# Attention: the next sequence's norm one tile per slot, queries, keys and values spread over slots; routed blocks: four row buffers, the sums loaded by ScalarE's queue

### What is the reference?

```python
h = encoder(x, ...)                                     # [8, 512, 256], six layers

# attention, 16 heads of 16, band of 32 tokens to each side
xn = layernorm(h)
q, k, v = xn @ Wq + bq, xn @ Wk + bk, xn @ Wv + bv      # in heads
scores = where(|i - j| <= 32, q @ k.T / sqrt(16), -inf)
h = h + (softmax(scores) @ v) @ Wo + bo

# experts: 16 routed (best 2 of 4 groups, then best 4 experts) and 2 shared
y = layernorm(h)
s = sigmoid(y @ w_gate.T)                               # top 4 of the allowed, weights sum to 1
routed = sum over the token's 4 experts of weight * (silu(y @ w1.T) * (y @ w3.T)) @ w2.T
h = h + routed + shared(y)
```

### What does the change do?

In attention, the norm of the next sequence (`x_shift` by VectorE, `x_norm` by ScalarE) is done one tile per slot at r = -8 to -5, behind ScalarE's other work of the slot, in place of all four tiles at r = -5. The first key half moves from r = -3 to r = -2, and the four values' products from r = -2, -1, 1, 3 to r = 0, 1, 2, 3; the waits follow. In the blocks' stage the rows have four buffers in place of three, placed in memory that attention has left, and all four are loaded ahead of the late experts' weights. The sums of attention are loaded on ScalarE's DMA queue, one sequence each four steps from step 10 on, in place of SyncE's queue, one each step from 12 on.

```diff
@@ -945,8 +945,8 @@
             self.all.append(ctx.enter_context(nc.semaphore("f_" + name)))
             return self.all[-1]
 
-        self.x_in, self.z_stored, self.back_in = ([sem(f"{n}{i}") for i in range(3)]
-                                                  for n in ("x_in", "z_stored", "back_in"))
+        self.x_in = [sem(f"x_in{i}") for i in range(4)]
+        self.z_stored, self.back_in = ([sem(f"{n}{i}") for i in range(3)] for n in ("z_stored", "back_in"))
         self.to_go_in, self.gone, self.acc_in, self.out_done = sem("to_go_in"), sem("gone"), sem("acc_in"), sem("out_done")
         self.sh_in, self.sh_hi_ready, self.sh_lo_ready = sem("sh_in"), sem("sh_hi_ready"), sem("sh_lo_ready")
         self.late_in, self.late_ready = sem("late_in"), sem("late_ready")
@@ -1253,7 +1253,7 @@
                 act_e.activation(kf[w % 2][:, c, :], ps_k[c][:, :], ACT.Identity, bias=bk[:, c:c + 1]).then_inc(k_ready, 1)
 
             def x_norm(w, i):
-                act_e.wait_ge(nb_ready, w)
+                act_e.wait_ge(nb_ready, 4 * w - 4 + i + 1)
                 wait(act_e, xT_ps, 2 * w)
                 act_e.activation(xn[:, i, :], x[w % 3][:, i, :], ACT.Identity, bias=nb[:, i:i + 1],
                                  scale=rs[:, i:i + 1]).then_inc(x_ready, 1)
@@ -1302,27 +1302,26 @@
                     if r in (6, 8, 10, 12):
                         oT_high(w, (r - 6) // 2)
                 for w, r in active(slot):
-                    if w > 0 and r == -5:
-                        for i in range(TT):
-                            x_norm(w, i)
                     if r == -4:
                         xT_high(w, 0)
                         xT_high(w, 1)
                     if r == -3:
                         query(w, 0)
+                    if r == -2:
                         key(w, 0)
-                    if r == -2:
-                        values(w, 0)
                         query(w, 1)
                     if r == -1:
                         key(w, 1)
-                        values(w, 1)
-                    if r in (1, 3):
-                        values(w, (r + 3) // 2)
+                    if r in range(TT):
+                        values(w, r)
                     if r in (11, 15):
                         yT_high(w, (r - 11) // 4)
                     if r in (13, 17):
                         gate_exp_of(w, (r - 13) // 4)
+
+                for w, r in active(slot):
+                    if w > 0 and r + 8 in range(TT):
+                        x_norm(w, r + 8)
                 if slot + 4 in range(EXPERTS):
                     w_high(slot + 4)
 
@@ -1351,12 +1350,12 @@
                 dve.wait_ge(mv_ready, n)
                 dve.tensor_tensor(ve[:, i:i + 1], mv[:, i, 1:2], ve[:, i:i + 1], ALU.add).then_inc(ve_ready, 1)
 
-            def x_shift(w):
-
-                dve.wait_ge(rs_ready, 4 * w)
+            def x_shift(w, i):
+
+                dve.wait_ge(rs_ready, 4 * w - 4 + i + 1)
                 dve.wait_ge(x_ready, 4 * w)
-                dve.scalar_tensor_tensor(out=nb[:, :], in0=mv[:, :, 0], scalar=-1.0, in1=rs[:, :], op0=ALU.mult,
-                                         op1=ALU.mult).then_inc(nb_ready, 1)
+                dve.scalar_tensor_tensor(out=nb[:, i:i + 1], in0=mv[:, i, 0:1], scalar=-1.0, in1=rs[:, i:i + 1],
+                                         op0=ALU.mult, op1=ALU.mult).then_inc(nb_ready, 1)
 
             def widen_bv():
                 dve.wait_ge(consts_in, 16 * 8)
@@ -1581,8 +1580,8 @@
                 if slot == -1:
                     sum_bias()
                 for w, r in active(slot):
-                    if w > 0 and r == -5:
-                        x_shift(w)
+                    if w > 0 and r + 8 in range(TT):
+                        x_shift(w, r + 8)
                     if r == -4:
                         xT_low(w, 0)
                         xT_low(w, 1)
@@ -1622,7 +1621,7 @@
                 elif which == 0:
                     pe.wait_ge(k_ready, 2 * w + 1)
                 elif c == 1:
-                    pe.wait_ge(v_ready, 4 * w + 1)
+                    pe.wait_ge(q_ready, 2 * w + 1)
                 if w == 0:
                     pe.wait_ge(attn_lo, which + 1)
                 (hi, lo), bank, done = ((wq, ps_q, q_ps), (wk, ps_k, k_ps))[which]
@@ -1632,7 +1631,7 @@
                 m.then_inc(done, 1)
 
             def values(w, n):
-                pe.wait_ge(*((q_ready, 2 * w + 1), (q_ready, 2 * w + 2), (k_ready, 2 * w + 2),
+                pe.wait_ge(*((k_ready, 2 * w + 2), (q_ready, 2 * w + 2), (v_ready, 4 * w + 1),
                              (v_ready, 4 * w + 2))[n])
                 if w == 0:
                     pe.wait_ge(attn_lo, 3)
@@ -1815,7 +1812,8 @@
         sh_lo = sb("sh_lo", [P, SHARED, 3 * D], F32R)
         to_go = [both.w1_raw[:, b, :].rearrange("p (t d) -> p t d", t=TT) for b in range(2)]
         to_go += [both.w2_raw[:, TT * b:TT * b + TT, :] for b in range(2)]
-        xb = [sb(f"xb{i}", [P, 2, D]) for i in range(3)]
+
+        xb = [buf[:, i:i + 2, :] for buf in (both.y, both.x) for i in (0, 2)]
         xT = [(sb(f"xT{i}_hi", [P, KD, 2 * P], F32R), sb(f"xT{i}_lo", [P, KD, 2 * P], F32R)) for i in range(2)]
         th, act_f = ([sb(f"{n}{i}", [P, 2, P]) for i in range(2)] for n in ("th", "act_f"))
         aT = [(sb(f"aT{i}_hi", [P, 2 * P], F32R), sb(f"aT{i}_lo", [P, 2 * P], F32R)) for i in range(2)]
@@ -1868,7 +1866,7 @@
         @block.sync
         def _(sp):
             def load_rows(n):
-                wait(sp, xT_ps, n - 2)
+                wait(sp, xT_ps, n - 3)
                 if n == PAIRS // SETS:
                     sp.wait_ge(gone, 16 * TILES * TOP)
                 if n < PAIRS:
@@ -1876,7 +1874,7 @@
                 else:
                     p = n - PAIRS
                     src = y_dram[p // 2, :, 2 * (p % 2):2 * (p % 2) + 2, :]
-                sp.dma_start(xb[n % 3][:, :, :], src).then_inc(x_in[n % 3], 16)
+                sp.dma_start(xb[n % 4], src).then_inc(x_in[n % 4], 16)
 
             def store_z(n):
                 sp.wait_ge(z_copied, n + 1)
@@ -1889,27 +1887,19 @@
                 sp.dma_start(out[p // 2, i * P:(i + 2) * P, :].rearrange("(t p) d -> p t d", p=P),
                              acc[:, 2 * p:2 * p + 2, :]).then_inc(out_done, 16)
 
-            load_rows(0)
+            for n in range(4):
+                load_rows(n)
             for e in range(LATE, EXPERTS):
                 load_expert(sp, ins, SHARED + e, late_raw[:, e - LATE, :], late_in)
-            load_rows(1)
-            load_rows(2)
             for b in range(SEQS):
                 sp.dma_start(to_go[b], y_dram[SEQS + b, :, :, :]).then_inc(to_go_in, 16)
             for e in range(SHARED):
                 load_expert(sp, ins, e, sh_raw[:, e, :], sh_in)
-            def load_sums(w):
-                if w == 0:
-                    sp.wait_ge(late_ready, 1)
-                    sp.wait_ge(sh_lo_ready, 1)
-                sp.dma_start(acc[:, TT * w:TT * w + TT, :], h_dram[w, :, :, :]).then_inc(acc_in, 16)
             for q in range(STEPS + 2):
-                if q + 3 < ROW_SETS:
-                    load_rows(q + 3)
+                if q + 4 < ROW_SETS:
+                    load_rows(q + 4)
                 if 0 <= q - 2 < PAIRS:
                     store_z(q - 2)
-                if q - 12 in range(BATCH):
-                    load_sums(q - 12)
             for p in range(SETS * TILES // 2):
                 store_out(p)
             sp.wait_ge(out_done, 16 * SETS * TILES // 2)
@@ -1956,9 +1946,18 @@
                 wait(act_e, z_stored[n % 3], 16 * (n // 3))
                 act_e.activation(zb[n % 3][:, :, :], ps_z[n % 2][:, :, :], ACT.Copy).then_inc(z_copied, 1)
 
+            def load_sums(w):
+
+                if w == 0:
+                    act_e.wait_ge(late_ready, 1)
+                    act_e.wait_ge(sh_lo_ready, 1)
+                act_e.dma_start(acc[:, TT * w:TT * w + TT, :], h_dram[w, :, :, :]).then_inc(acc_in, 16)
+
             for q in range(-1, STEPS + 2):
                 if q + 1 < STEPS and not shared_of(q + 1):
                     xT_high(rows_of(q + 1))
+                if q - 10 in range(0, 4 * BATCH, 4):
+                    load_sums((q - 10) // 4)
                 if 0 <= q < STEPS:
                     tanh(q)
                 if 0 <= q - 1 < STEPS:
@@ -2060,11 +2059,11 @@
                 return tuple(w[:, e, cols].rearrange("p e d -> p (e d)") for w in (w_hi, w_lo))
 
             def turn_rows(n):
-                pe.wait_ge(x_in[n % 3], 16 * (n // 3 + 1))
+                pe.wait_ge(x_in[n % 4], 16 * (n // 4 + 1))
                 wait(pe, xT_lo, n - 1)
                 for k in range(KD):
                     for i in range(2):
-                        m = pe.transpose(ps_x[n % 2][:, k, i * P:(i + 1) * P], xb[n % 3][:, i, k * P:(k + 1) * P],
+                        m = pe.transpose(ps_x[n % 2][:, k, i * P:(i + 1) * P], xb[n % 4][:, i, k * P:(k + 1) * P],
```

### What did one profiled run look like?

How to read it: one execution, slowest core, us unless ns; L and a number is a source line. 1 busy time by engine, 2 the same in 40 slices (tenths; PEclk the granted TensorE clock), 3 DMA queues, 4 the chain that set the end, 5 groups by cost and what they waited for, 6 DMA issues and landing times. The chain is left out here.

```text
span 2715.5 us, 57930 instructions
## 1 busy us (share of the span) xinstructions
PE 2482.1 (91%) x20168; PEld 2260.3 (83%) x20168; DVE 2047.0 (75%) x5262; ACT 1312.7 (48%) x2229; POOL 1445.3 (53%) x1326
## 2 busy tenths in 40 slices
PE   4999999999999999999999999968999878389997
PEld 3899989998999899998999899857777766389887
DVE  5777787778777877778777877746677776556878
ACT  2555555555555555555555555436444333256542
POOL 6555565567655655566655655543212246272645
PEclk8999999999999999999999999979999997699999
DMA  5110011101110111002100002021011013496854
GB/s 129 69 38 34 18 53 47 46 20 53 47 45 17 22 59 46 31 20 69 46 31 13 23 16 78 12 67 54 33 41 40 25 65 111 165 315 202 253 171 159
DMA packets 130735, 189.19 MB, mean 70 GB/s; under 512 B 13680, under 2 KB 105200, under 8 KB 130544
## 3 DMA queue, kind: packets, MB, share of 16 engines
q1 hardware_dynamic: 116720, 148.87, 16.3%
q0 software_dynamic: 13824, 37.77, 4.6%
HBM read 85.92 MB, written 74.97 MB: 59 GB/s over the span
## 5 line engine op out<-in xcount | busy, mean ns | idle before, releaser
L318 POOL TENSOR_TENSOR hid_lo<-hid,hid_hi 128x512 fp32r<-128x512 f32 x384 | 512.5, 1348 | 50.6 <-ACT hid_hi L413 49.8
L408 ACT ACTIVATE hid<-ps_hid,b 128x512 f32<-128x512 f32 x384 | 264.7, 689 | 424.3 <-PE ps_hid L36 335.7
L34 PE MATMUL ps_hid<-w_hi,hid_lo 128*128 128x256 f32 x1536 | 449.0, 292 | 3.6 <-POOL hid_lo L318 3.6
L35 PE MATMUL ps_hid<-w_lo,hid_hi 128*128 128x256 f32 x1536 | 436.4, 284 | 0.0
L36 PE MATMUL ps_hid<-w_hi,hid_hi 128*128 128x256 f32 x1536 | 435.7, 284 | 0.0
L340 POOL TENSOR_TENSOR rs<-ve,minus_half 128x1 f32<-128x1 f32 x192 | 130.6, 680 | 512.4 <-DVE ve L611 511.9
L34 PE MATMUL ps_hid<-h1T_hi,w_lo 128*128 128x512 f32 x768 | 307.1, 400 | 10.4 <-ACT hid L408 8.4
L34 PEld LDWEIGHTS ps_hid<-w_hi,hid_lo 128*128 128x128 f32 x1536 | 295.8, 193 | 15.3 <-issue 11.2
L35 PE MATMUL ps_hid<-h1T_lo,w_hi 128*128 128x512 f32 x768 | 302.7, 394 | 0.0
L36 PE MATMUL ps_hid<-h1T_hi,w_hi 128*128 128x512 f32 x768 | 301.3, 392 | 0.0
L35 PEld LDWEIGHTS ps_hid<-w_lo,hid_hi 128*128 128x128 f32 x1536 | 296.0, 193 | 0.0
(11 more groups left out here) (292 smaller groups left out, 7068.8 us busy)
## 6 DMA issues: line engine op xcount, KB each, us to landing
hraw<-state SPq DMA_DIRECT2D x48, 512.0 KB, 3.0
sorted_x<-zeros SPq DMA_DIRECT2D x20, 1024.0 KB, 5.5
f_xb<-sorted_x SPq DMA_DIRECT2D x80, 256.0 KB, 4.2
sorted_z<-f_zb SPq DMA_DIRECT2D x80, 256.0 KB, 3.5
w_raw<-in_w SPq DMA_DIRECT2D x12, 1024.0 KB, 10.1
w_raw<-in_moe SPq DMA_DIRECT2D x48, 128.0 KB, 2.3
y_dram<-a_y SPq DMA_DIRECT2D x8, 512.0 KB
w_raw<-y_dram SPq DMA_DIRECT2D x8, 512.0 KB, 6.3
```

The costliest lines, as they stand in the source:

```text
L34: pe.matmul(out, a[1], b[0], start=first, stop=False)
L35: pe.matmul(out, a[0], b[1], start=False, stop=False)
L318: pool.tensor_tensor(hid_lo[:, f, :], hid[f % 2][:, :], hid_hi[:, f, :].bitcast(F32), ALU.subtract).then_inc(hid_lo_ready, 1)
L408: act.activation(hid[f % 2][:, :], ps_hid[f % 2][:, :], ACT.Relu, bias=b1[:, f:f + 1]).then_inc(hid_ready, 1)
```

### How fast was the old version?

| | |
|---|---|
| time, median of 3 runs | 2716.16 us (2714.78 to 2725.0) |
| the profiled execution: its own time | 2717.54 us |
| its span in the trace | 2715.5 us |
| TensorE busy | 2482.1 us (91%) |
| VectorE busy | 2047.0 us (75%) |
| GpSimd busy | 1445.3 us (53%) |
| ScalarE busy | 1312.7 us (48%) |
| mean granted clock of TensorE | 0.963 |

### What was predicted before the run?

The prediction took TensorE to bound both changed stages, with only its idle time to win. From 2716 us it took 5 us for attention and 5 us for the blocks, giving 2706; it predicted 2705 us, 8 times in 10 between 2692 and 2716.

### Faster or slower?

New time over old: 0.9917, so faster.

The kernel with the change takes 2695.84 us (2694.28 to 2698.04, 4 runs) against 2717.15 us (2714.78 to 2725.0) before: a ratio of 0.9917 with a 95% interval of 0.9896 to 0.9939, faster by 21 us. The profiled execution has a span of 2696.1 us against 2715.5 us before.

What follows compares the result with a forecast made beforehand.

Steps and rivals of the forecast that it cites:

- TensorE bounds both stages, and only its idle time can be won: Attention and blocks' stages: TensorE is the limit in both, so a gain can come only from its idle time.
- The waits for the transposed scores fall by 13 of 30.5 us: Attention: TensorE waits 30.5 us in 24 places for ScalarE's copy of the transposed scores; 13 us of it won.
- A new wait for the key's bank, 1.0 us in each of eight sequences, 8 us: Attention, slot r == -2: TensorE waits for the key's eviction from the shared PSUM bank, 1.0 us per sequence, 8 us lost.
- Attention: 5 us won: Attention stage in all: 13 us won on the copies of transposed scores, 8 us lost to the key's bank.
- the pieces of the prediction: Attention, queries, keys and values moved: two waits shorter by 0.5 us each, one new wait of 1 us; ratio 0.9995.
- The blocks: 7 us won in the steps and 2 lost ahead of the first product, 5 in all: Blocks' stage: fourth buffer and spread sums win 7 us of row waits; row loads ahead of late experts' weights lose 2.
- The way to a slower time: Bank wait costs 2 us per sequence, evened slots win only 5 us, sums delay ScalarE's tanh: 2722 us; slower had 0.05.

### Why was the prediction right in its direction and wrong in its size?

The prediction was 2705 us (its sum 2706), 11 us less than before, half from attention and half from the blocks. Measured were 2695.84 us, 21 us less. The time lies in the range given (2692 to 2716), but the gain was nearly twice the forecast, and a gain of over 0.5%, as it came, had been given the smaller chance, 0.38.

**The main cause.** TensorE stands idle for less time, since it waits less for ScalarE and VectorE in attention and for rows in the blocks' stage. Between the two profiled executions its idle time in the whole span fell from 233.4 to 215.6 us, 17.8 us of the 19.4 that separate them. With only attention changed the kernel took 2704.46 us against 2718.76 (ratio 0.9949); with only the blocks' stage changed 2709.75 (0.9973): 14 and 9 us. In attention TensorE's waits for ScalarE's copies of the transposed scores fell from 32.5 to 17.7 us in the kernel with attention alone, and its idle time from 73.6 to 62.1 us; in the blocks' stage its 9.5 us of waits for rows behind the first product went to none. A higher clock in attention adds a smaller part (below).

**TensorE bounds both stages, and only its idle time can be won: right, but not all.** Busy time stayed in the whole change (2482.1 and 2480.5 us), but with only the norm moved it was 2475.0 us, by a higher clock for the same work, and the sum had no term for the clock.

**The waits for the transposed scores fall by 13 of 30.5 us: right.** They fell by 14.0 us (from 32.5, counted from the first scores on). Piece by piece it went as read from the evictions' lengths: 2.63 us behind the four norms became 1.16, and 1.26 us behind a key and a value eviction 0.77, while the slot that gained a norm beside a value eviction got 0.67.

**A new wait for the key's bank, 1.0 us in each of eight sequences, 8 us: right in mechanism, somewhat too high.** It is there as 6.1 us in seven sequences, 0.8 to 1.1 us each. But it was also taken for a plain loss. With the first key half put back beside the query, the 6.1 us of waits went and the kernel took 2697.98 us, ratio 0.993 against 0.9917 for the whole change: no gain that can be measured. TensorE's idle time in attention was 56.1 us against 63.0, but it ran more time at its lower clock (57.8 us against 37.4). Why the clock fell more often there is not shown.

**Attention: 5 us won. This is the step that failed; it was 14.** The sum had one wait to win and one to pay, the same in each sequence. Of TensorE's idle time in attention the whole change won 10.6 us (73.6 to 63.0): 14.0 less for the copies, 6.1 paid for the key's bank in place of 8, and 2.2 less in a wait that the sum left out, the one for VectorE to take the scores out of their bank (19.0 to 16.8). What is missing to 14 us is not idle time; the clock can account for it (below).

With only the queries, keys and values moved, the wait left out is the main term: it fell from 19.0 to 11.2 us, and the kernel took 2710.33 us against 2718.23 (ratio 0.9971), where the pieces of the prediction gave it next to nothing: two waits shorter by half a us in each sequence, against 1.0 us for the bank. So the half of the change that was taken for neutral was worth 8 us. But not in every sequence. 9.3 of the 19.0 us were a single wait, in the seventh sequence, behind 10.4 us in which VectorE works out where the first half's rows go (2173.6 to 2184.0 us). The same wait before and with queries, keys and values moved:

```profile
2186.68 1.19 PE L1658 MATMUL a_ps_s<-a_band_r,a_ident_r 128*128 128x512 f32 x2 [9.34 <-DVE a_s L1393]
```

```profile
2182.65 1.19 PE L1656 MATMUL a_ps_s<-a_band_r,a_ident_r 128*128 128x512 f32 x2 [6.52 <-DVE a_s L1391]
```

A product of the values now stands in that slot, where TensorE had little beside its unit, and fills a part of the wait. Most of the rest of the 7.8 us lies behind the slots r = 0, 2 and 4 of the first two sequences and the seventh. In the third to sixth sequences TensorE had no wait over 0.2 us for the scores' bank to lose, and their time did not fall: 232.8 us against 232.2.

The norm alone gave 2711.16 us against 2718.76 (0.998), and that by way of the clock: its idle time was 72.6 us against 73.6, since 6.7 us less wait for ScalarE became 4.4 us more for the scores' bank and 1.6 us more for VectorE's division. In time the two moves add up to attention alone (0.998 x 0.9971 = 0.9951 against 0.9949).

**The blocks: 7 us won in the steps and 2 lost ahead of the first product, 5 in all: right in mechanism, a little low.** The routed steps took 243.9 us against 252.2, 8.3 won, and the time ahead of the first product rose by 1.3 us. Three row loads now stand ahead of the late experts' weights; the kernels with that order of loads have 33.5 to 34.4 us there, those with the old one 31.8 to 32.7. Which of the two moves it was had been left open: the fourth buffer with the sums as before took the steps from 252.2 to 248.0 us, and the sums on ScalarE's queue, spread over four times as many steps, from there to 244.2 (which of the two, queue or spreading, was not tried). The steps of before show what was won; each figure below is the time from one turn of the rows to the next, worked out from the starts in the timeline:

```
before, steps 13 to 22: 3.1 3.7 4.3 4.6 4.7 3.7 3.5 3.5 4.1 2.8
after,  steps 13 to 22: 2.8 3.0 2.8 3.3 2.8 3.2 2.8 3.1 2.8 3.3
```

**The way to a slower time** (the bank wait costing 2 us in each sequence, the evened slots winning only 5 us, the sums delaying ScalarE's tanh) did not come about in any of its three parts: the wait was 0.8 to 1.1 us, the slots won 14, and no wait of TensorE for the activation grew.

**What the clock did.** In the kernel before, six of the seven waits behind the four norms were followed by a fall of TensorE's clock. The fourth of them, in stretches (length, TensorE's busy time and count, and, third from the end, the granted clock):

```profile
2001.00:2008.90 7.90, 7.18 (x125) 6.24 (x117) 7.03 (x19) 1.47 (x4) 2.84 (x4) 1.00 0.01 2
2008.90:2011.50 2.60, 0.04 (x4) 0.00 (x0) 2.36 (x8) 2.60 (x6) 1.27 (x2) 0.96 0.00 0
2011.50:2015.00 3.50, 3.43 (x18) 3.46 (x18) 3.36 (x7) 1.43 (x3) 0.00 (x0) 0.54 0.00 0
2015.00:2020.00 5.00, 5.00 (x86) 4.23 (x85) 4.61 (x13) 2.77 (x4) 0.00 (x0) 1.00 0.02 5
```

TensorE stands idle for 2.6 us, then runs 3.4 us at 1.2 GHz (granted clock 0.54 in this stretch, which holds little of the full clock), then at 2.4 GHz again. The same is seen at 1844, 1895, 1953, 2069 and 2127 us, behind waits of 2.00, 3.36, 2.62, 2.62 and 2.62 us. Behind the seventh, 2.63 us at 2200 us, the clock stayed up (granted clock 1.00 from 2196 to 2203 us). With the norm one tile per slot the wait at that place is 1.16 us and the clock stays up:

```profile
2001.20:2004.60 3.40, 3.16 (x50) 2.99 (x50) 3.10 (x10) 2.83 (x5) 0.15 (x1) 1.00 0.00 0
2004.60:2006.00 1.40, 0.12 (x5) 0.05 (x2) 1.39 (x2) 0.58 (x2) 0.00 (x0) 1.00 0.00 0
2006.00:2009.40 3.40, 3.38 (x48) 2.77 (x49) 3.26 (x12) 0.93 (x1) 0.00 (x0) 1.00 0.00 0
```

The Trainium skill ("TensorE: Matmul & The Clock Gate", section "What's actually happening") says that the gate lets through half or all of the clock pulses according to how busy TensorE has lately been; the traces agree, with the two levels and six falls behind seven norms.

The clearest place is the first two sequences. For the same 1300 matmuls TensorE was busy there 91.9 us before (96.0 and 96.2 in the two other executions with the old attention), at a granted clock of 0.95 (0.91), and 87.7 to 88.1 us, at 1.00, with the norm alone, with attention alone and with the whole change. With only the queries, keys and values moved it was 89.7 us (0.98), with the first key half put back 90.5 us (0.96). Over all runs the mean granted clock of an execution was 0.9625 before (23 runs) and 0.965 in each of the four with the whole change. How much time this gives is less certain. From the end of the encoder to the last count TensorE was busy 437.4 us with the whole change and 438.5, 443.5 and 444.2 us in the three executions with the old attention, 1 to 7 us more; it was idle 80.5 us against 91.0, 91.3 and 88.9. So by these traces idle time is the larger part of attention's gain, 8 to 11 us, and the clock's part is of 1 to 7 us.

### What carries over to other kernels?

In a pipeline of slots where each engine runs a fixed list, read every wait of the bounding engine, not only the longest: work of the bounding engine moved into slots in which it waited for another engine was worth 8 us here. But look where a summed wait stands before taking it as so much per round: half of the 19.0 us was one wait, and the four middle sequences had none of it. When a wait is shortened, check whether it only moves to the next engine: of 6.7 us won from ScalarE with the norm alone, 6.0 came back as waits for VectorE. And have more than one execution of the kernel before at hand: idle time repeated within 1.5 us, the time at the lower clock did not (44 to 58 us). For the row loads that compete with the burst of sums, one more buffer and the thinner burst each gave about half.

### What did the runs show of the hardware?

Waits taken out of TensorE's list did not all come back as time. With the first key half put back, the clock fell even where TensorE had no idle time at all:

```profile
2011.90:2015.60 3.70, 3.70 (x22) 2.95 (x20) 3.08 (x15) 0.00 (x0) 0.98 (x2) 1.00 0.30 124
2015.60:2018.10 2.50, 2.50 (x46) 2.43 (x45) 0.50 (x2) 0.00 (x0) 0.58 (x1) 1.00 0.07 26
2018.10:2021.60 3.50, 3.50 (x38) 2.52 (x38) 0.43 (x1) 3.21 (x5) 0.33 (x1) 0.51 0.01 2
```

What TensorE did in the 2.5 us before this fall were the product with the values (32 matmuls of 17 columns) and the gate (12 of 16 columns); then it ran at 1.2 GHz (granted clock 0.51 in the third stretch). In the kernel before the clock falls in the same way at 1967 us, behind the same work. And of seven idle stretches of 2.0 to 3.4 us behind the norms of that kernel six were followed by a fall, while one of 2.63 us was not.
